# Routing tokens in two halves, tile one-hots without numbers, and the first gathers issued by the routing stage

## The diff under test

- The choice of experts, the counts and the ranks inside an expert are computed half by half. `rank(0)` and the row one-hots of the first half come before `choice(1)`, and `rank(1)` carries the first half's totals on. Each half's counts are two matmuls with 128 columns instead of two with 256 for both.
- A token's place inside its expert is split into tile and row before the expert's first tile is added, so the row needs no count of the other half.
- The token's number multiplies the row one-hot (32 operations of 128 elements, each with two per-partition scalars) instead of the tile one-hot. The tile one-hot has 40 columns and is the moving side of the inversion as it is; before, the moving side had 2 x 39 columns, made by one more VectorE and one ScalarE operation.
- `hrow` outlives the routing stage, the gather buffers `hs` lie in it, and the first 6 gathers are issued by GpSimd at the end of the routing block, as soon as `token_in` is written and all stores have landed.

```diff
+        RING = 6
+        hrow = sb("hrow", [P, TILES, DM])
+        hs = hrow[:, 0:3 * RING, :].rearrange("p (r c) n -> p r (c n)", c=3)
+        hs_loaded = [sem(f"hs_loaded{i}") for i in range(RING)]
+
+        def take_in(pool, n):
+            pool.indirect_dma_start(hs[:, n % RING, :], None, row_dram,
+                                    bass.IndirectOffsetOnAxis(ap=token_in[:, n:n + 1], axis=0)
+                                    ).then_inc(hs_loaded[n % RING], 16)
...
-            hrow = sb1("hrow", [P, TILES, DM])
...
-            O = sb1("O", [P, E_ * TILES], F32R)
-            L_by_e = sb1("L", [P, E_ * TILES])
-            W_by_e = sb1("W", [P, E_ * TILES])
-            O_te, L, W = (x.rearrange("p (e t) -> p t e", e=E_) for x in (O[:], L_by_e[:], W_by_e[:]))
+            O = sb1("O", [P, HALVES, E_ * TH], F32R)
+            L_by_e = sb1("L", [P, HALVES, E_ * TH])
+            W_by_e = sb1("W", [P, HALVES, E_ * TH])
+            O_te, L, W = ([x[:, u].rearrange("p (e t) -> p t e", e=E_) for u in range(HALVES)]
+                          for x in (O, L_by_e, W_by_e))
             iota = sb1("iota", [P, E_])
-            carry = sb1("carry", [P, E_ * TILES])
-            tile_no = sb1("tile_no", [P, NT])
+            carry = sb1("carry", [P, E_ * TH])
+            EVEN = NT + NT % 2
...
-            place_in_tile = sb1("place_in_tile", [P, TILES, 2, NT], F32R)
-            in_row = sb1("in_row", [P, 4, 8, P], F32R)
-            place, rest = sb1("place", [P, 1]), sb1("rest", [P, TILES])
+            tile_hot = sb1("tile_hot", [P, TILES, EVEN], F32R)
+            in_row = sb1("in_row", [P, TILES, P], F32R)
+            number, base_of = sb1("number", [P, TILES]), sb1("base_of", [P, TILES])
...
-                    pool.iota(rest[:], pattern=[[TJ * P, HALVES], [S, B], [P, TJ]], base=0, channel_multiplier=0,
-                              allow_small_or_imprecise_dtypes=True)
-                    pool.iota(place[:], pattern=[[0, 1]], base=1, channel_multiplier=1,
+                    pool.iota(number[:], pattern=[[TJ * P, HALVES], [S, B], [P, TJ]], base=1, channel_multiplier=1,
                               allow_small_or_imprecise_dtypes=True)
                     pool.iota(pad_no[:], pattern=[[P, NT]], base=TILES * P + 1, channel_multiplier=1,
                               allow_small_or_imprecise_dtypes=True).then_inc(const_ready, 1)
                     for q in range(B, QS):
                         router_root(c, pool, q)
+                    pool.wait_ge(h_stored, 16 * QS)
+                    for u in range(HALVES):
+                        pool.wait_ge(x_stored[u], 16 * B)
+                    pool.wait_ge(g_stored, 16 * QS)
+                    pool.wait_ge(token_ready, 1)
+                    for n in range(RING):
+                        take_in(pool, n)
...
-                    gates(1)
-                    gates(2)
+                    for q in range(1, B):
+                        gates(q)
                     exponentials(1)
-                    for q in range(3, QS):
+                    for q in range(B, QS):
                         gates(q)
-                    act.wait_ge(one_hot, 1)
-                    act.wait_ge(const_ready, 3)
-                    act.activation(place_in_tile[:, :, 0, :], in_tile, ACT.Copy, scale=place[:, 0:1]
-                                   ).then_inc(place_ready, 1)
...
+                    def count(u):
+                        pe.wait_ge(o_ready, u + 1)
+                        pe.matmul(counts[:, u, 1], ones_r[:], O[:, u], start=True, stop=True)
+                        pe.matmul(counts[:, u, 0], upper_r[:], O[:, u], start=True, stop=True).then_inc(count_ready, 1)
+
                     for q in range(QS):
                         if q + 1 < QS:
                             turn(q + 1)
                         choose(q)
-
-                    pe.wait_ge(o_ready, 2)
-                    pe.wait_ge(copied_r, 1)
-                    pe.matmul(counts[:, 1], ones_r[:], O[:], start=True, stop=True)
-                    pe.matmul(counts[:, 0], upper_r[:], O[:], start=True, stop=True).then_inc(count_ready, 1)
-
-                    pe.wait_ge(place_ready, 1)
-                    pe.wait_ge(rest_ready, 1)
+                        if q == 5:
+                            pe.wait_ge(copied_r, 1)
+                            count(0)
+                    count(1)
+
+                    pe.wait_ge(tile_hot_ready, 1)
                     for t in range(TILES):
-                        if t % 8 == 0:
-                            pe.wait_ge(in_row_ready, t // 8 + 1)
-                        last = pe.matmul(np_[:, 0:2 * NT], in_row[:, t // 8, t % 8, :],
-                                         place_in_tile[:, t].rearrange("p a n -> p (a n)"),
+                        if t % 4 == 0:
+                            pe.wait_ge(in_row_ready, t // 4 + 1)
+                        last = pe.matmul(np_[:, 0:EVEN], in_row[:, t, :], tile_hot[:, t, :],
                                          start=(t == 0), stop=(t == TILES - 1))
                     last.then_inc(inv_ready, 1)
...
+                    def rank(u):
+
+                        dve.wait_ge(score_ready, u + 1)
+                        dve.wait_ge(count_ready, u + 1)
+                        dve.wait_ge(o_ready, u + 1)
+                        order.then(dve.tensor_copy(W[u], tot[u]))
+                        if u:
+                            first = W_by_e[:, 1, 0:E_ * TH:TH]
+                            order.then(dve.tensor_tensor(first, first, L_end[:], ALU.add))
+                        order.then(dve.tensor_tensor_scan(L_by_e[:, u], carry[:], W_by_e[:, u], 0.0, ALU.mult, ALU.add))
+                        order.then(dve.tensor_copy(L_end[:], L[u][:, TH - 1, :]))
+                        order.then(dve.tensor_tensor(L[u], L[u], tot[u], ALU.subtract))
+                        order.then(dve.tensor_tensor(L[u], L[u], pre[u], ALU.add))
+                        order.then(dve.tensor_tensor(L[u], L[u], O_te[u].bitcast(F32), ALU.mult))
+                        at = slice(u * TH, (u + 1) * TH)
+                        order.then(dve.tensor_reduce(tmp[:, at], L[u], AX.X, ALU.add))
+                        order.then(dve.tensor_copy(tile_i[:, at], tmp[:, at]))
+                        order.then(dve.tensor_scalar(tile_i[:, at], tile_i[:, at], 7, None, ALU.arith_shift_right))
+                        order.then(dve.tensor_copy(tile_of[:, at], tile_i[:, at]))
+                        order.then(dve.scalar_tensor_tensor(row_of[:, at], tile_of[:, at], -float(P), tmp[:, at],
+                                                            ALU.mult, ALU.add))
+
+                    def rows_hot(u):
+                        for t in range(u * TH, (u + 1) * TH):
+                            last = dve.tensor_scalar(in_row[:, t, :], row_no[:], row_of[:, t:t + 1], number[:, t:t + 1],
+                                                     ALU.is_equal, ALU.mult)
+                            if t % 4 == 3:
+                                last.then_inc(in_row_ready, 1)
...
+                    rank(0)
+                    rows_hot(0)
                     choice(1)
...
+                    rank(1)
+
+                    order.then(dve.tensor_scalar(cnt[:, 0, :], L_end[:], float(P - 1), None, ALU.add))
                     order.then(dve.tensor_copy(cnt_i[:], cnt[:, 0, :]))
                     order.then(dve.tensor_scalar(cnt_i[:], cnt_i[:], 7, None, ALU.arith_shift_right))
                     order.then(dve.tensor_copy(cnt[:, 1, :], cnt_i[:]))
                     order.then(dve.tensor_tensor_scan(cnt[:, 2, :], full1[:, 0:E_], cnt[:, 1, :], 0.0, ALU.mult, ALU.add))
                     order.then(dve.tensor_tensor(cnt[:, 3, :], cnt[:, 2, :], cnt[:, 1, :], ALU.subtract))
...
+                    for u in range(HALVES):
+                        last = order.did(dve.tensor_tensor(L[u], O_te[u].bitcast(F32), over_t(cnt[:, 3, :]), ALU.mult))
+                    dve.wait_ge(dve_order, last)
+                    for u in range(HALVES):
+                        last = order.did(dve.tensor_reduce(base_of[:, u * TH:(u + 1) * TH], L[u], AX.X, ALU.add))
+                    dve.wait_ge(dve_order, last)
+                    order.then(dve.tensor_tensor(tile_of[:], tile_of[:], base_of[:], ALU.add))
+                    dve.tensor_tensor(tile_hot[:], tile_of[:].unsqueeze(2).broadcast_to([P, TILES, EVEN]),
+                                      tile_no[:].unsqueeze(1).broadcast_to([P, TILES, EVEN]), ALU.is_equal
+                                      ).then_inc(tile_hot_ready, 1)
+                    rows_hot(1)
                     order.then(dve.tensor_tensor(ends, cnt[:, 2, :].unsqueeze(1).broadcast_to([P, NT, E_]),
-                                                 tile_no[:].unsqueeze(2).broadcast_to([P, NT, E_]), ALU.is_le))
-                    order.then(dve.tensor_reduce(tile_no[:], ends, AX.X, ALU.add))
```

(82 more changed lines are left out.)

## What the kernel has to compute

```python
x_red = x @ w_red
logits = x_red @ wg_n.T                  # 4096 tokens, 8 experts
gates = softmax(logits, axis=1)
scores = max(gates, axis=1)
idx = argmax(gates, axis=1)
h = (einsum('nc,ech->neh', x, W1) + b1)[token, idx]   # 256 -> 512
h = gelu(h)
o = (einsum('nh,ehc->nec', h, W2) + b2)[token, idx]   # 512 -> 256
o = o * scores[:, None]
# and after it, for each token: x + gb * o
```

## Where the time went without the edit

| what | before |
|---|---|
| time, median of 3 runs | 1271.1 us |
| the profiled execution, its time | 1268.27 us |
| its span | 1266.2 us |
| mean granted TensorE clock | 0.914 |
| busy in the span: PE, DVE, ACT, POOL | 1049.6, 809.3, 672.2, 391.0 us |
| 1071.00 to 1079.50 us: PE busy, DVE busy, granted clock | 8.40, 0.07 us, 0.50 |
| 1079.50 to 1093.00 us: PE busy, DVE busy, granted clock | 0.80, 12.32 us, 0.50 |
| 1093.00 to 1100.40 us: PE busy, DVE busy, granted clock | 7.02, 4.83 us, 0.50 |
| 1100.40 to 1107.00 us: PE busy, DVE busy, granted clock | 0.00, 1.21 us, 0.50 |
| the two count matmuls of 256 columns (L2209, L2210) | 0.58, 0.42 us |
| ScalarE's copy of a turned tile (L2429) | 0.37 us |
| 1120.00 to 1140.00 us: PE busy, granted clock | 20.00 us, 1.00 |

### Its profile

One profiled execution on the slowest core, in us unless ns is written; L12 is line 12 of the kernel. 1 busy time (PEld: TensorE's weight loads), 2 busy tenths in 40 slices (PEclk: granted clock), 3 DMA queues, 4 the chain that ended last, 5 costly groups with the idle time before them and its releaser, 6 DMA issues. The chain is left out here.

```text
span 1266.2 us, 24340 instructions
## 1 busy us (share of the span) xinstructions
PE 1049.6 (83%) x9622; PEld 909.4 (72%) x9623; DVE 809.3 (64%) x1492; ACT 672.2 (53%) x1097; POOL 391.0 (31%) x323
## 2 busy tenths in 40 slices
PE   6979998997993896766899788677689979399996
PEld 5667887996992484655699647565579869399996
DVE  6695673648648639985776705997576465545554
ACT  5573642433422556884555255688455456355552
POOL 1000001104004327990111031799012022145553
PEclk9898998998996997998999899799799985599998
DMA  8050002000000000011000000001100039444441
GB/s 287 1 140 1 1 1 104 1 1 1 2 1 1 0 9 27 27 46 39 1 18 18 17 0 13 26 26 44 38 18 18 17 128 359 136 139 136 138 138 45
DMA packets 45658, 68.42 MB, mean 54 GB/s; under 512 B 5793, under 2 KB 37298, under 8 KB 45428
## 3 DMA queue, kind: packets, MB, share of 16 engines
q1 hardware_dynamic: 39224, 45.39, 10.9%
q0 software_dynamic: 4992, 19.54, 5.0%
q10 hardware_dynamic: 1344, 2.11, 0.5%
HBM read 46.02 MB, written 17.73 MB: 50 GB/s over the span
## 5 line engine op out<-in xcount | busy, mean ns | idle before, releaser
L1289 ACT COPY at_area<-at_work 128x512 f32<-128x512 f32 (+1 forms) x120 | 81.4, 721 | 86.8 <-PE at_work L1397 36.3
L1790 ACT ACTIVATE ml_rT<-ml_f,cols 128x512 fp32r<-128x512 f32 x64 | 44.3, 692 | 86.6 <-PE ml_f L47 86.5
L52 DVE TENSOR_TENSOR ml_rT<-ml_r_in,ml_rT 128x512 fp32r<-128x512 f32 x64 | 44.1, 689 | 66.0 <-ACT ml_r_in L1791 65.8
L2400 PE MATMUL moe_up<-moe_hsT,moe_w_up 128*128 128x128 f32 x624 | 77.2, 278 | 0.0
L2400 PEld LDWEIGHTS moe_up<-moe_hsT,moe_w_up 128*128 128x128 f32 x624 | 74.1, 195 | 0.1
L2414 PE MATMUL moe_dn<-moe_w,moe_aT 128*128 x312 | 73.8, 380 | 0.0
L1437 PE MATMUL at_work<-l_k_room,at_area 32*32 32x128 f32 x2048 | 48.7, 298 | 30.1 <-DVE l_t_room L1596 27.8
L45 PE MATMUL ml_f<-ml_w,ml_rT 128*128 128x256 f32 x256 | 72.7, 284 | 0.0
L47 PE MATMUL ml_f<-ml_w,ml_rT 128*128 128x256 f32 x256 | 72.4, 283 | 0.0
L46 PE MATMUL ml_f<-ml_w,ml_rT 128*128 128x256 f32 x256 | 72.4, 283 | 0.0
L1397 PE MATMUL at_work<-w_qk,l_H 128*128 128x512 f32 x128 | 60.9, 631 | 10.9 <-ACT l_H L1285 10.9
(11 more groups left out here) (338 smaller groups left out, 3306.0 us busy)
## 6 DMA issues: line engine op xcount, KB each, us to landing
row_dram<-X SPq DMA_DIRECT2D x16, 512.0 KB, 2.9
moe_w<-in_moe_w SPq DMA_DIRECT2D x16, 512.0 KB, 9.8
l_k_room<-at_area SPq DMA_DIRECT2D x128, 32.0 KB, 1.8
row_dram<-moe_hrow SPq DMA_DIRECT2D x8, 512.0 KB, 7.6
X<-in_x SPq DMA_DIRECT2D x6, 512.0 KB, 9.7
rows<-mod_rows_dram SPq DMA_DIRECT2D x1, 3072.0 KB, 11.4
w_ffn<-in_w_ffn SPq DMA_DIRECT2D x1, 2048.0 KB, 16.0
l_k_room<-in_w SPq DMA_DIRECT2D x2, 1024.0 KB, 5.0
```

Of the source, the lines that this page charges most:

```text
L1289: return act.copy(out, in_)
L1790: act.activation(rT[:, n % RING, 0, :], f1[:, n % 2, :], ACT.Relu, bias=c.cols[:, col:col + 1])
L2400: last = pe.matmul(up[:, j % 2, m, :], w_up[:, j % 2, k, m * P:(m + 1) * P], hsT[:, j % 2, k, :], start=(k == 0), stop=(k == KD - 1))
```

## Measured

About level: a run takes 0.3% more time than it did.

The changed kernel takes 1274.41 us (median of 20 runs, 1272.40 to 1280.34) against 1271.35 us of the kernel before in 20 runs beside it. The ratio is 1.003, 95% interval 1.0019 to 1.0042: about 3.8 us slower (the two medians lie 3.06 us apart). That lies above the predicted range, close to the 1274 us that the prediction had named for its strongest way to the other side (GpSimd issues slower, or the block's end waits for the gathers to land). The profiled execution took 1273.03 us, with a span of 1270.8 us (before: 1266.2 us).

The account below looks back on a forecast made before the run. The prediction took one chain to bound the kernel: second-half choice, counts, ranks, one-hots, inversion, token_in, step into the second block. 3.2 us won less 2.5 us given back is about 0.7 us gain: 1270.4 us, range 1267.8 to 1272.6.

Parts of the forecast that it names:

- strongest way to the other side: At the routing block's end: GpSimd issues slower or the end awaits landed gathers, some 4 us more, about 1274 us.
- The step that failed: Step into the second block: starts after six gather issues, 7.6 us, then ScalarE's first copy 1.5 us after the last routing operation.
- the other terms: Step into the second block: ScalarE's copy (1.04 us) and the turned tile take 1.8 us before the first up matmuls.
- all ways to a slowdown together: Whole kernel: slower by over 0.2%, chance 0.10.
- The 2.8 us between the tile one-hots and the inversion: Routing chain: 2.8 us of further one-hots go, since half of the row one-hots stand ready.
- this term of 1.0 us: Inversion on TensorE: 32 matmuls with 40 columns instead of 78, some 187 ns each, 6.0 us instead of 7.02.
- The count matmuls of the first half: From second half's choice to tile one-hots: a loss of about 0.6 us, as they sit between TensorE's logit matmuls.
- The one operation fewer behind the inversion: Between inversion and token_in: one operation fewer, named without its own size, with token_in about 3.2 us sooner in all.

## Looking back

### Why the prediction was wrong

**The main cause.** The end of the routing block waits for GpSimd's DMA queue, and no engine starts the second block before that. Six gathers take 7.50 us to issue, and behind the last issue lie 4.06 us more until TensorE's first instruction of the second block, about as long as the last gather needs to land. From the gather indices to the first up matmuls it takes 14.95 us instead of 8.37. With the gathers put back into the second block the kernel took 1267.19 us (0.9975 of the kernel before), and with the gathers left in the routing block but its end freed from the wait for GpSimd's DMA queue 1267.06 us (0.9972). The changed kernel itself stands at 1.003, and the kernel before with the gathers moved alone at 1.005.

That this wait is what costs the time is shown by these runs. That it ends when the last gather lands is supported, not proven: the gathers' data stopped between 1109 and 1110 us, the last landing is estimated at 1110.2 us (its issue began at 1105.82, and the median time to landing was 4.4 us), and TensorE started at 1110.83. With an explicit wait for all six landings in front of the block's end it started 4.70 us after the last issue instead of 4.06, so the end adds no long fixed time to the landing. An end that takes this long beside the landing, for another reason, is not ruled out.

**The step that failed.** The prediction let the second block start when GpSimd had issued six gathers, 7.6 us, plus the 1.5 us that ScalarE had needed from the last routing operation to its first copy. The issue time was right (7.50 us). The 1.5 us were read from a block end at which no indirect DMA was in flight, and carried over to one with six. They were 5.10 us (from 1106.77, the end of the last issue, to ScalarE's copy at 1111.87). The forecast was 10.9 us from the gather indices to the up matmuls, and it missed 4.05 us: 3.6 by this step, and 0.94 us from the written indices to the first issue, which the sum put at nothing; the other terms were 0.5 us too long. The prediction had named just this case, that the block's end waits for the gathers to land, at some 4 us and 1274 us, and given all ways to a slowdown together a chance of 0.10. The mechanism of that rival fits. That its number was met so closely (1274.41 us) is partly luck, since it left out the longer time at the lower clock (below) and its start, 1271.1 us, was below the 1271.35 us measured beside the changed kernel. That a gather lands 4.6 us after its issue was in the profile before; what was missing was the question which engine has to see it landed before the block can end.

The Trainium skill ("Perfetto Trace Analysis", section "DMA Instruction — SWDGE (GPSIMD)") says that the profiler's end of such a DMA is the moment its descriptors are written, not the one when the data have moved. This case's trace agrees: a record of 0.95 us on GpSimd, and 4.4 us from its start to the landing. So GpSimd's row looks idle in a stretch in which its transfers are still under way.

**A term left out: the clock.** TensorE also worked longer at its lower clock in the profiled execution. The granted clock was 0.50 until 1118 us, with TensorE in continuous work since 1113.28 and at rest for 13.2 us before its first transposes; before the change the rest was 7.0 us, the continuous work began at 1109.12 and the clock stood at 0.99 from 1112 on. From the first up to the first down matmuls it took 6.38 us against 4.95, 1.43 us more. How much of this the change causes stays open. The same stretch took 5.46 us with the gathers back in the second block, 5.88 us with the block's end freed from the wait, and 6.02 us with the gathers moved alone. It took 5.28 us in the kernel that also awaits the landing, whose rest was the longest (13.8 us), so the length of the rest alone does not set it. These are single profiles, and the term is small beside the 6.58 us (14.95 - 8.37) that lie ahead of the up matmuls.

**The routing part: near in its sum, in part by luck.** The gather indices were forecast 3.2 us sooner. In the profile they came 2.6 us sooner, counted from the choice of the first half as the forecast does (37.13 us against 39.72). The gain of the rest of the change without the moved gathers measured 3.2 us, with an interval from 1.1 to 5.3 us. The terms missed to both sides:
- The 2.8 us between the tile one-hots and the inversion went, as forecast.
- Forty columns instead of 78 were to shorten each of the 32 matmuls from 219 to 187 ns. They stayed at 219 ns (7.01 us for 32). So this term of 1.0 us brought nothing. The weight load of each takes as long, 6.90 us for 32 or 216 ns, and is the likely limit. The profile before gave a hint: its logit matmuls, with 8 columns at the same clock, left a record every 213 ns (6.83 us for 32 records), each with a weight load of its own. They work on f32, and each matmul of the program leaves two records there, so the comparison is one of records. The Trainium skill ("TensorE: Matmul & The Clock Gate", section "LDWEIGHTS (loading the stationary operand)") gives a load of 128 columns as 128 / 1.2 = 107 ns, without a clock. At the full clock the up matmuls' loads come near it (1.86 us for 16, 116 ns). At the lower clock the measurement differs: 216 ns, twice the figure.
- The count matmuls of the first half were to cost 0.6 us on the chain. In the profile the start of the second choice moved by 0.46 us against the first half's choice. The stretch from there to the tile one-hots was equal (11.02 against 11.10 us), since new short operations took the place of those that were halved.
- The one operation fewer behind the inversion, 0.24 us, was named but is not in the forecast's 3.2 us, which 2.8 + 1.0 - 0.6 already gives.

### What to carry to other kernels

In this kernel the six indirect DMAs that GpSimd issued ahead of a block's end held that end for all engines, beyond the end of their records on GpSimd and about until they had landed. So work moved forward across such a boundary can hold every other engine longer than it saves. Either leave it behind the boundary, or end the block with a barrier that leaves GpSimd's queue out and let the semaphores of the transfers guard the data. Here the second form was worth 0.58% between two forms of the same kernel (1.003 against 0.9972), and the first came out the same (0.9975). And before a matmul's moving side is made narrower, look whether matmuls with fewer columns at the same clock are any shorter in the profile, and how long their weight loads take: here 40 columns took as long as 78.

### What the runs showed of the hardware that was not expected

- The end of a block waited for GpSimd's DMA queue with indirect DMAs in flight: 4.06 us from the end of the last issue to the first instruction behind the barrier, twice, in two kernels. With an explicit wait for the landing ahead of it, it was 4.70 us.
- With that wait left out, other engines passed the block's end while GpSimd was still issuing its gathers: ScalarE's first copy of the second block started at 1104.27 us, the last issue ended at 1108.28. The copy still came 3.9 us after the last routing operation, against 1.5 us with no gather in the block.
- At 1.2 GHz a matmul with a new weight tile of 128 columns took 219 ns with 40 moving columns and with 78. The records of the f32 logit matmuls, with 8 moving columns, came every 213 ns.
- The 16 row one-hots of 128 elements with two scalars per partition took 4.19 us, 262 ns each. Per element they are slower than the operation they replaced (1024 elements in 1.16 us, half of all rows in 2.3 us), but half of them fell into idle time and the other half ran beside the inversion.
